# Attention with pairs of weighing products, separate ones-products and later statistics

**Profiler page.** How to read it: one execution, slowest core, us unless ns; L and a number is a source line. 1 busy time by engine, 2 the same in 40 slices (tenths; PEclk the granted TensorE clock), 3 DMA queues, 4 the chain that set the end, 5 groups by cost and what they waited for, 6 DMA issues and landing times.

```text
span 947.5 us, 11963 instructions
## 1 busy us (share of the span) xinstructions
PE 923.3 (97%) x4416; PEld 671.4 (71%) x4416; DVE 614.8 (65%) x757; ACT 354.8 (37%) x577; POOL 313.1 (33%) x241
## 2 busy tenths in 40 slices
PE   4989899999999999999999999999999999999998
PEld 3655455655665566567888888888888888888886
DVE  6765777677767777877767555644765365557437
ACT  3335555555555555663322312213212213122120
POOL 4446777787778777882100000000000000000000
PEclk9979999999999999999999999999999999999999
DMA  6522423352336236701302101002010002010012
GB/s 255 115 64 67 112 68 90 89 157 68 90 90 156 68 90 178 223 4 42 111 1 71 64 1 44 1 1 78 12 45 1 0 24 66 1 45 23 23 44 89
DMA packets 27304, 65.66 MB, mean 69 GB/s; under 512 B 4720, under 2 KB 4976, under 8 KB 25456
## 3 DMA queue, kind: packets, MB, share of 16 engines
q1 hardware_dynamic: 26592, 64.25, 24.1%
q10 hardware_dynamic: 656, 0.66, 0.2%
HBM read 32.25 MB, written 7.34 MB: 42 GB/s over the span
## 4 chain that ended last, share of the span: by engine, by line
PE 93%; DVE 5%; ACT 1%; DMA 1%; issue 0%; POOL 0%; DVEq 0%; POOLq 0%
PE bank L385 16%; PE bank L386 15%; PE bank L387 15%; PE max_banks L385 9%; PE max_banks L386 9%; PE max_banks L387 9%; PE bank L508 7%; PE bank L540 6%; PE max_banks L522 3%; DVE neg_max L1073 2%; PE max_banks L554 1%; PE bank L488 1%; PE bank L496 1%; PE max_banks L496 1%; DMA lora_raw<-lora_in 1%
## 5 line engine op out<-in xcount | busy, mean ns | idle before, releaser
L942 ACT ACTIVATE probs<-bank 128x512 f32<-128x512 f32 x256 | 152.2, 596 | 115.0 <-PE bank L508 114.6
L801 POOL TENSOR_TENSOR p_sum<-p_sum,probs 128x512 f32<-128x512 f32 x128 | 175.0, 1392 | 13.8 <-ACT probs L942 12.7
L1073 DVE TENSOR_REDUCE neg_max<-max_banks 128x4 f32<-128x2048 f32 x64 | 146.6, 2291 | 34.7 <-PE max_banks L522 34.0
L801 POOL TENSOR_TENSOR p_sum<-probs 128x512 f32<-128x512 f32 x64 | 84.3, 1347 | 82.3 <-PE max_banks L554 72.0
L508 PE MATMUL bank<-stack 97*128 97x512 f32 x256 | 110.6, 433 | 0.1
L1251 DVE TENSOR_TENSOR h<-max_banks,silu 128x512 f32<-128x512 f32 x30 | 20.7, 691 | 92.4 <-PE max_banks L387 92.3
L818 ACT ACTIVATE hT_hi<-h 128x2048 fp32r<-128x2048 f32 x15 | 28.8, 1917 | 133.7 <-PE bank L387 85.1
L385 PE MATMUL bank<-xn2T_hi,gu_hi 128*128 128x512 f32 x192 | 74.8, 390 | 0.0
L385 PE MATMUL max_banks<-xn2T_hi,gu_hi 128*128 128x512 f32 x192 | 74.8, 390 | 0.0
L387 PE MATMUL max_banks<-xn2T_hi,gu_lo 128*128 128x512 f32 x192 | 74.7, 389 | 0.0
L387 PE MATMUL bank<-xn2T_hi,gu_lo 128*128 128x512 f32 x192 | 74.7, 389 | 0.0
(11 more groups left out here) (173 smaller groups left out, 1955.3 us busy)
## 6 DMA issues: line engine op xcount, KB each, us to landing
stack<-qk_parts SPq DMA_DIRECT2D x192, 128.0 KB, 2.4
gu_raw<-w_gu_in SPq DMA_DIRECT2D x16, 512.0 KB, 3.6
x_in<-x_in SPq DMA_DIRECT2D x8, 512.0 KB, 5.3
x_res<-x_in SPq DMA_DIRECT2D x16, 256.0 KB, 3.0
dn_raw<-w_down_in SPq DMA_DIRECT2D x4, 1024.0 KB, 4.9
x_dram<-x_res SPq DMA_DIRECT2D x12, 256.0 KB, 2.4
x_in<-x_dram SPq DMA_DIRECT2D x6, 512.0 KB, 8.6
y<-x_dram SPq DMA_DIRECT2D x3, 1024.0 KB, 7.5
```

The lines of the kernel that those rows point to most:

```text
L801: nc.gpsimd.tensor_tensor(p_sum[:, j, :], a, probs[:, kt % 2, j, :], ALU.add)\
L942: nc.scalar.activation(probs[:, kt % 2, j, :], ps_s[u % 2][:], ACT.Exp, scale=SCALE)\
L1073: nc.vector.tensor_reduce(neg_max[:, n % 2, t:UNITS:TT], max_banks[:], AX.X, ALU.max, negate=True)\
```

**Timings so far.**

- median of the runs: 947.76 us
- profiled execution: own time, span: 949.43 us, 947.5 us
- busy PE, DVE, ACT, POOL: 97%, 65%, 37%, 33%
- chain that ended last: PE, DVE, ACT: 93%, 5%, 1%
- PE busy in 80 to 100 us, in 100 to 120 us: 18.02 us, 18.73 us
- granted clock in 50 to 55, 60 to 65, 65 to 70 us: 0.66, 0.58, 0.74

**Computes.**

```python
def lora_linear(x, W, b, Bm, Am):
    out = jnp.einsum('bld,od->blo', x, W) + b
    upd = jnp.einsum('blr,or->blo', jnp.einsum('bld,rd->blr', x, Bm), Am)   # rank 16
    return out + SCALING * upd
...
scores = jnp.einsum('bhqd,bhkd->bhqk', q, k) * SCALE
attn = jax.nn.softmax(scores, axis=-1)
out = jnp.einsum('bhqk,bhkd->bhqd', attn, v)
...
x = x + attention(layernorm(x))
h = jax.nn.silu(layernorm(x) @ w_gate) * (layernorm(x) @ w_up)     # width 2048
x = x + keep_2_largest_of_4(h) @ w_down
```

**Change tried.** Two weighings now run in a row, in the units 0 and 8 (before: one in each of 0, 4, 8 and 12). The ones-products stay in unit 4, without a weighing beside them, and write the bank of the weighed values once ScalarE has copied that out. The maxima go in front of both, mostly to the units 0, 4, 8 and 12 (before 0, 6, 8 and 12). The output projection's adapter (12 matmuls and what follows them) goes from before the loop into the groups 1 and 2, the second sequence's statistics from the units 2 and 3 of group 0 to its units 9 to 11, with the normalisation in group 1. The fourth transposition of each later layer norm joins the other three in unit 3. Sixteen products with the identity are added at the start.

```diff
-BN0_AT, AGGR0_AT, NORMALISE0_AT = {2: (0, 1), 3: (2, 3)}, 3, {7: (0,), 10: (1,), 11: (2,), 14: (3,)}
-LN_AT = {3: (0, 1, 2), 7: (3,)}
+BN0_AT, AGGR0_AT, NORMALISE0_AT = {9: (0, 1), 10: (2, 3)}, 11, {1: 0, 3: 1, 5: 2, 7: 3}
+LN_AT = {3: (0, 1, 2, 3)}
+O_WEIGHT_LO_AT = (3, 5, 7, 11)
+LORA_O_UNIT = 3
+LORA_O_AT = {LORA_O_UNIT: (0, 1), 15: (2, 3)}
...
+WARM_UP = 16
...
 def max_units(n):
-    return (0 if n else 2, 6, 9 if n % GROUPS == 1 else 8, 13 if n == 1 else 12)
+    return (2 if n in (0, 2) else 0, 6 if n in (0, 2) or n % GROUPS == 1 else 4, 9 if n % GROUPS == 1 else 8, 13 if n == 1 else 12)
...
             def sums(n):
                 pe.wait_ge(psum_added, ADDS * (n + 1))
-                dst = ps_sum
...
-                elif n < NG - 2:
-                    pe.wait_ge(m_done, TT * (n + 2) + 2)
+                else:
+                    pe.wait_ge(o_evac, n + 1)
+                    dst = ps_o
...
+            pe.wait_ge(consts_ready, 3)
+            for _ in range(WARM_UP):
+                nc.tensor.matmul(banks[6][:, 0:P], ident[:], ident[:], start=True, stop=True)
...
                     scores(n, u)
-                    if u % GH == 0 and (n or u):
-                        weigh(*((n, u // GH - 1) if u else (n - 1, KK - 1)))
-                    if u == SUM_UNIT and n:
-                        sums(n - 1)
                     if u in max_units(n):
...
                             maxima(ahead, t)
+                    if u == 0 and n or u == UNITS // 2:
+                        for kt in range(2):
+                            weigh(*((n, kt) if u else (n - 1, 2 + kt)))
+                    if u == SUM_UNIT and n:
+                        sums(n - 1)
...
+                    if n == 1 and u in LORA_O_AT:
+                        pe.wait_ge(m_done, TT * 2 + 2 if u < UNITS // 2 else TT * 3 + 1)
+                        for c in LORA_O_AT[u]:
+                            lora_vo(3, c)
...
+            weigh(NG - 1, KK - 2)
             weigh(NG - 1, KK - 1)
```

More of the change, by code:

```diff
@@ L145, in block_kernel @@
         lora_lo = sb("lora_lo", 192, [2, D], F32R)
-        lora_hi = sb("lora_hi", 168, [2, D], F32R)
+        lora_hi = sb("lora_hi", 152, [2, D], F32R)
         o_raw = sb("o_raw", 196, [2, L])
@@ L193, in block_kernel @@
         ps_s, ps_m, ps_o, ps_pj = banks[0:2], banks[2:6], banks[6], (banks[7], banks[6])
-        ps_maxT, ps_ln, ps_sum = ps_m[0], (ps_m[0], ps_m[1], ps_m[2], ps_m[1]), ps_m[3]
-        ps_lora = [[banks[i] for i in of] for of in ((0, 2, 0, 2), (1, 3, 4, 5), (0, 1, 0, 1), (0, 1, 0, 1))]
+        ps_maxT, ps_ln = ps_m[0], ps_m
+        ps_lora = [[banks[i] for i in of] for of in ((0, 2, 0, 2), (1, 3, 4, 5), (0, 1, 0, 1), (3, 4, 3, 4))]
         ps_ln0 = (banks[4], banks[5], banks[7], banks[6])
@@ L533, in weigh @@
                 if kt == 0 and n:
-                    pe.wait_ge(o_evac, n)
+                    pe.wait_ge(sum_kept, n)
                 if kt == 0 and n == 0:
@@ L566, in lora_vo @@
                     pe.wait_ge(lora_done[m], c - 1)
-                elif m == 3:
-                    pe.wait_ge(lora_done[2], c + 3)
                 for term in range(3):
                     lora(m, c, term)
+            pe.wait_ge(consts_ready, 3)
+            for _ in range(WARM_UP):
+                nc.tensor.matmul(banks[6][:, 0:P], ident[:], ident[:], start=True, stop=True)
             pe.wait_ge(lora_lo_done, 1)
@@ L600, in _ @@
             maxima(0, 2)
-            for c in range(2):
-                lora_vo(3, c)
             pe.wait_ge(w_lo_done[2], KT)
@@ L609, in _ @@
             transpose_max(0)
-            for c in range(2, KT):
-                lora_vo(3, c)
-            pe.wait_ge(lora_done[3], KT)
             maxima(1, 0)
+            pe.wait_ge(lora_done[2], KT)
             pe.wait_ge(consts_ready, 3 + RING)
@@ L628, in _ @@
                         if ahead < NG:
[L629 to L632, removed]
+                            if slot == 1 and b and u // GH == 1:
+                                pe.wait_ge(ln_done, TT * (b + 2))
+                            if n == 2 or n == 1 and u > LORA_O_UNIT:
+                                pe.wait_ge(lora_done[3], 2 * n)
                             maxima(ahead, t)
+                    if u == 0 and n or u == UNITS // 2:
[3 more added lines that the diff above has]
+                        sums(n - 1)
                     if slot == 1 and b and u == 2 * GH + 1 or n == 2 and u == 0:
@@ L782, in _ @@
             pool.wait_ge(consts_ready, 3 + RING)
-            weight_lo(3)
             for n in range(NG):
@@ L789, in _ @@
                 for kt in range(1, KK):
-                    if n == 0 and kt == 2:
+                    if n == 0 and kt == KK - 1:
                         inverse_deviation(1)
@@ L910, in _ @@
             keep_v(0)
-            weight_hi(3, 0)
-            weight_hi(3, 1)
             keep_v(1)
@@ L915, in _ @@
             store_row(0)
-            weight_hi(3, 2)
-            weight_hi(3, 3)
             for n in range(NG):
@@ L945, in _ @@
                         keep_o(n - 1)
+                    if n == 1 and u in (5, 6):
+                        weight_hi(3, u - 5)
+                    if n == 2 and u in (2, 3):
+                        weight_hi(3, u)
                     if u == MAX_T_UNIT + 1 and n + 1 < NG:
@@ L1088, in weight_lo, with weight_o_lo @@
                     .then_inc(w_lo_done[m], 1)
+            def weight_o_lo(c):
+                dve.wait_ge(w_hi_done[3], c + 1)
+                nc.vector.tensor_tensor(w_lo[3][:, c], w_raw[3][:, c], w_hi[3][:, c].bitcast(F32), ALU.subtract)\
+                    .then_inc(w_lo_done[3], 1)
             def keep_sum(n):
@@ L1094, in keep_sum @@
                     dve.wait_ge(o_norm, n)
-                nc.vector.transpose(recip[:], (ps_sum_last if n == NG - 1 else ps_sum)[:]).then_inc(sum_kept, 1)
+                nc.vector.transpose(recip[:], (ps_sum_last if n == NG - 1 else ps_o)[:]).then_inc(sum_kept, 1)
             def reciprocal(n):
@@ L1172, in _ @@
             reduce(0, 2)
-            add_lora(3, 0)
-            add_lora(3, 1)
             reduce(0, 3)
-            add_lora(3, 2)
-            add_lora(3, 3)
             reduce(1, 0)
@@ L1186, in _ @@
                         ln_lo(1, LN_FIRST_AT[u - 1], ps_ln1)
-                    if slot == 1 and b and u == 8:
-                        ln_lo(b + 1, TT - 1, ps_ln[TT - 1])
                     if key and key[0] in ("q", "k"):
@@ L1194, in _ @@
                     if slot == 1 and b and u == 4:
-                        for t in range(TT - 1):
+                        for t in range(TT):
                             ln_lo(b + 1, t, ps_ln[t])
+                    if UNITS * n + u - 1 - UNITS in LORA_O_AT:
+                        for c in LORA_O_AT[UNITS * n + u - 1 - UNITS]:
+                            add_lora(3, c)
+                    if n == 2 and u in O_WEIGHT_LO_AT:
+                        weight_o_lo(O_WEIGHT_LO_AT.index(u))
                     if u == SUM_UNIT and n:
@@ L1216, in _ @@
                             aggregate(layer)
-                    if n == 0:
-                        for t in NORMALISE0_AT.get(u, ()):
-                            normalise(1, t)
+                    if n == 1 and u in NORMALISE0_AT:
+                        normalise(1, NORMALISE0_AT[u])
                     if b and UNITS * slot + u in NORMALISE_AT:
```

**After the run.** Change in run time: +0.62%.

The changed kernel takes 953.59 us (median of five runs, 952.63 to 955.41) against 948.05 us before (five runs as well, the first three among them): ratio 1.0062, 95% interval [1.0045, 1.008]. It is slower, by 5.5 us. The profiled execution has a span of 952.4 us, 4.9 us more than before.

The account below looks back on a forecast made before the run. TensorE, busy 97% of the span, was taken as the bound, its own issue time alone counting in the steady groups. The terms -4 + 5 - 2 - 1.5 - 1 + 1.5 + 0.5 gave about -1.5 us: 946 us, range 939.5 to 951.5.

Parts of the forecast that it names:

- the adapter's term: Adapter matmuls moved from the start, which must then wait for the row maxima, into group 1, waiting for a reduction: 1.5 us lost.
- the way to slower that the forecast named: The projection's bank is waited for in more units than the nine, without any gain in clock: 952 us; slower had 0.16.
- The steady groups: Fewer tile-shape switches save 0.3 us per group, about 4 us; unit 12 without its weighing loses about 5 us.
- The forecast wait: Unit 12: the next projection waits some 0.5 us for VectorE to free its bank, in nine groups, about 5 us lost.
- Group 0: Moved statistics leave about 1.2 us of a 2.9 us wait: 2 us saved, and 1.5 us for less time at lower clock.
- The products with the identity: At the start they fill an idle TensorE before 9.66 us and may bring the higher clock earlier: perhaps 1 us saved.
- The fourth transposition: Four transpositions together in unit 3 may cost 0.5 us.

**Why the prediction was wrong.**

The forecast was 946 us with a range of 939.5 to 951.5; 953.6 us was measured, and slower by over 0.5% had been given a chance of 0.16.

**The main cause is the output projection's adapter, moved from ahead of the loop into groups 1 and 2.** With the adapter alone put back, the changed kernel took 946.9 us, the same as before (ratio 1.0001 [0.9985, 1.0018]); with the adapter alone moved, the old kernel took 956.3 us against 948.0. So the rest of the change is worth nothing or little, and this part costs 6.7 us by the medians. With one weighing of group 1 put back in its unit 12, it costs 5.0 us (951.8 against 946.8), in the old kernel 8.3 us.

**The step that failed** is the adapter's term: "the adapter's matmuls are only moved, ...: 1.5 us lost". It set the matmuls in the groups against the same matmuls saved ahead of the loop. Hardly anything was saved there. Once they are gone, TensorE waits at that place for the row of maxima to be transposed, copied and stored (0.82 and 1.98 us in the changed kernel): from the third set of maxima to the first score of the loop it is 11.15 and 11.19 us with the adapter's matmuls ahead of the loop, 10.48 to 10.51 us without, so 0.7 us saved for twelve matmuls. In the groups they are paid in full. Of the 5.4 us that group 1 lost against the run with the adapter back, 1.59 us are the first six matmuls, 0.64 us a wait for the reduction that frees their bank, and 2.86 us the last six, at half clock; 0.3 us are left over. Group 2 lost another 1.5 us; 1.0 us of it is unit 13, where the next projection waits 0.7 us for VectorE. The forecast had said itself that the start "must then wait for the row of maxima", and did not draw from it that most of the matmuls were free there. Nor was it the way to slower that the forecast named, more waits on the projection's bank.

The spans of these two traces differ by 6.5 us: 6.9 us in the groups 1 and 2 and 1.3 us by which the loop starts later in the changed kernel, less 1.7 us by which its group 0 is shorter. The start scatters from trace to trace by more than that. Group 0's part goes with the clock, which was 0.89 from 45 to 60 us in the changed kernel and 0.77 with the adapter back; whether the adapter's place brings that about is open, as a kernel with the adapter in the groups (row maxima one unit earlier) had the clock of 0.77 too, and a group 0 of 24.3 us.

A better place for the second half was no cure: in a dense stretch of group 2 the kernel took 953.0 us, since group 2 grew by 3.6 us where group 1 shrank by 3.7. What counted was that the work stood in the groups at all, and with it the remainders of the output weights, which went from GpSimd to VectorE: in the changed kernel VectorE works on one of them from 121.60 to 123.35 us, right ahead of the release that TensorE waits for. How much the remainders cost by themselves was not tested.

**The steady groups**: 4 us saved by fewer shape switches against 5 us for the projection's bank in unit 12, a net loss of 1 us, was forecast. The net loss was 2.5 us in groups 3 to 14. The waits of unit 12 are 7.0 us in these groups, so by difference some 4.5 us were saved beside them. The cause of the waits is the one named, that a read-out lost the weighing which covered it, but the wait that shows is another: the maxima wait 0.58 to 0.67 us in 13 groups for ScalarE's copy of the row maxima, in the same unit. The forecast wait stands behind it: with the row transposed one unit earlier eight waits on the projection's bank stood there (4.2 us), and the kernel stayed at 954.6 us. The forecast counted only the nine groups that hand over a q or k; the row is copied in the others as well. That the weighings would cover both again is read from the trace before and was not run in these groups.

**Group 0**: 3.5 us of gain was forecast from the statistics' move, 5.3 us came, about 1 us of it a weighing that moved out. The wait of TensorE on VectorE, 2.9 us before, is 1.1 us with the statistics moved, near the 1.2 us that the forecast left of it, and the clock, 0.58 and 0.74 from 60 to 70 us before, was 1.00 there. That the statistics alone brought the gain is not shown: in the trace with only the adapter moved, and the statistics where they had been, that wait was gone and the group took 24.9 us against 28.3 before; with the statistics moved and the adapter ahead of the loop it took 24.7 us. Both moves take work from VectorE ahead of that wait. The statistics' move was not run by itself.

**The products with the identity**: 1 us was forecast. The first projection starts at 18.27 us in place of 18.53, with the clock at 0.50 in 10 to 15 us; more is not to be seen, and they were not run alone. **The fourth transposition**, forecast at 0.5 us, shows no new wait in the changed kernel.

**The clock** was no term of the loss in the forecast, and a part of it: in the changed kernel it is at half from about 95 to 105 us. It is no more than a part: the last six adapter matmuls took 2.86 us there, and six took 1.6 us at full clock. With the adapter back the clock still fell, and the time was that of before all the same. With the adapter back and one weighing of group 1 put back in unit 12 it stayed up, and groups 1 and 2 took 46.7 us in place of 48.1 us with the adapter back alone; the medians, 946.8 and 946.9 us, do not tell the two apart. With that weighing back and the adapter still in the groups it fell, only later. What tips it stays open, with one trace for each kernel.

**What to carry to other kernels.**

Work on the busiest engine is free only where that engine would wait anyway. Before moving a piece from the front into a dense loop, ask what the front will do in its place: if the next step waits for a transfer, the front gets hardly shorter (0.7 us here for twelve matmuls), and the loop gets longer by the whole piece. When a product is taken from between a producer and its reader, list every read-out that it covered, not only the largest: here the row of maxima and the projection's bank were both covered by one weighing, and taking the first wait away (14 waits, 9.2 us) only uncovered the second, with the time unchanged (953.6 and 954.6 us).

**What the runs showed of the hardware.**

- In the changed kernel the granted clock fell to 0.50 at about 95 us, and TensorE had not stood still for more than 1.3 us at a time in that group: waits of 0.35, 1.29, 0.36 and 0.64 us in 90 to 97.4 us, 3.09 us busy in 90 to 95 us, came ahead of and into ten microseconds at half clock. With the adapter ahead of the loop and one weighing of group 1 in unit 12, two stretches with 3.50 and 3.58 us busy of 5 went by at 1.00; with the adapter ahead of the loop alone, 3.57 of 5 came with a fall.
- Two weighings in a row took 1.86 us, one by itself about 1.0 us, so a change of tile shape is some 0.1 us, small beside the waits of 0.58 to 0.67 us that the reordering opened.
- Six adapter matmuls of 16 rows and 512 columns took 1.6 us between dense ones at full clock and 2.86 us at half clock.
